# Third layer: sixteen result gathers issued one behind each closed tile

**Profile.** How to read it: one execution, slowest core, us unless ns; L and a number is a source line. 1 busy time by engine, 2 the same in 40 slices (tenths; PEclk the granted TensorE clock), 3 DMA queues, 4 the chain that set the end, 5 groups by cost and what they waited for, 6 DMA issues and landing times. The chain is left out here.

```text
span 1960.1 us, 44089 instructions
## 1 busy us (share of the span) xinstructions
PE 1693.6 (86%) x17561; PEld 815.6 (42%) x17561; DVE 1460.9 (75%) x2798; ACT 1137.4 (58%) x2246; POOL 284.2 (15%) x394
## 2 busy tenths in 40 slices
PE   4699999999999996789998797892679999999967
PEld 2222222232322223434444544782325555555546
DVE  5889999999999963675555607556879899999725
ACT  3278888888888884232222254452317777777744
POOL 0001000000000000000000345543012232111123
PEclk8789999999999998799998899996659999999988
DMA  4111111122111101124233259961511111111032
GB/s 137 38 48 63 61 52 50 51 80 63 56 51 33 27 11 43 65 50 110 88 91 139 81 174 324 304 187 32 189 47 30 32 37 36 34 32 31 8 89 81
DMA packets 78037, 154.52 MB, mean 79 GB/s; under 512 B 18684, under 2 KB 35964, under 8 KB 74136
## 3 DMA queue, kind: packets, MB, share of 16 engines
q1 hardware_dynamic: 63152, 121.57, 20.1%
q0 software_dynamic: 14384, 29.29, 4.8%
q10 hardware_dynamic: 296, 0.85, 0.1%
HBM read 102.23 MB, written 48.89 MB: 77 GB/s over the span
## 5 line engine op out<-in xcount | busy, mean ns | idle before, releaser
L785 ACT ACTIVATE heads_probs<-heads_pS 128x512 f32<-128x512 f32 (+3 forms) x1664 | 853.1, 572 | 213.9 <-PE heads_pS L664 205.6
L808 DVE TENSOR_REDUCE heads_run_max<-heads_pM 128x1 f32<-128x1024 f32 x512 | 598.7, 1218 | 50.4 <-PE heads_pM L686 47.9
L664 PE MATMUL heads_pS<-heads_qs,heads_ks 75*32 75x512 bf16 (+3 forms) x6656 | 601.8, 371 | 11.7 <-ACT heads_probs L785 8.7
L726 PE MATMUL heads_pO<-heads_probs,heads_vh 128*32 128x512 f32 (+2 forms) x3328 | 438.2, 570 | 3.2 <-ACT heads_probs L785 1.4
L664 PEld LDWEIGHTS heads_pS<-heads_qs,heads_ks 75*32 75x32 bf16 x6656 | 189.4, 95 | 305.1 <-ACT heads_probs L785 162.7
L664 PE MATMUL heads_pM<-heads_ks,heads_qs 72*32 72x512 bf16 (+3 forms) x2560 | 277.8, 368 | 11.2 <-DMA heads_qs<-k_parts_dram 8.9
L819 DVE TENSOR_REDUCE heads_run_max<-heads_pM 128x1 f32<-128x512 f32 x384 | 246.6, 683 | 17.2 <-PE heads_pM L664 13.7
L686 PE MATMUL heads_pM<-heads_ks,heads_qs 64*128 64x512 bf16 x512 | 183.1, 395 | 42.7 <-DVE heads_run_max L808 29.4
L572 POOL DMA_DIRECT2D k_head_out_dram<-heads_ot x120 | 62.4, 526 | 875.7 <-DVE heads_ot L842 644.7
L686 PE MATMUL heads_pM<-heads_kd,heads_qd 64*128 64x512 bf16 x512 | 183.1, 395 | 0.0
L664 PEld LDWEIGHTS heads_pM<-heads_ks,heads_qs 72*32 72x32 bf16 x2560 | 97.9, 97 | 109.1 <-DVE heads_run_max L819 37.1
(11 more groups left out here) (375 smaller groups left out, 2022.1 us busy)
## 6 DMA issues: line engine op xcount, KB each, us to landing
top_weights<-k_comb_dram SPq DMA_DIRECT2D x128, 128.0 KB, 3.0
second_w<-in_L_W_dram SPq DMA_DIRECT2D x12, 1024.0 KB, 11.3
k_hid_slots_dram<-k_zeros SPq DMA_DIRECT2D x8, 1152.0 KB, 4.7
k_h_slots_dram<-second_work SPq DMA_DIRECT2D x48, 192.0 KB, 2.7
second_work<-k_hid_slots_dram SPq DMA_DIRECT2D x48, 192.0 KB, 3.5
k_parts_dram<-proj_part SPq DMA_DIRECT2D x12, 512.0 KB, 4.0
heads_qs<-k_parts_dram SPq DMA_DIRECT2D x64, 96.0 KB
heads_ks<-k_parts_dram SPq DMA_DIRECT2D x60, 96.0 KB
```

Source lines behind the costliest of these rows:

```text
L664: mm = pe.matmul(out[cols, :], still[:, cols], moving, start=start, stop=stop)
L726: mm = pe.matmul(pO[k * 32:k * 32 + VW, int(second), o:BLK], vh[c][:, t, :], probs[u % 2][:, k * BLK + o:(k + 1) * BLK], start=first_chunk ...
L785: act.activation(probs[u % 2][:, k * BLK + c0 - b * BLK:(k + 1) * BLK], pS[:, slot, 0:c1 - c0], ACT.Exp)\
L808: dve.reduce_max(run_max[:, i, blocks[0][0] // 2:blocks[0][0] // 2 + 1], both.rearrange("p k c -> p (k c)"), AX.X).then_inc(taken, 2)
```

**Timings so far.**

| What | Value |
|---|---|
| median of 3 runs | 1968.07 us |
| the profiled execution | 1961.85 us, span 1960.1 us |
| TensorE (PE) busy | 1693.6 us, 86% of the span |
| VectorE (DVE) busy | 1460.9 us, 75% |
| ScalarE (ACT) busy | 1137.4 us, 58% |
| GpSimd (POOL) busy | 284.2 us, 15% |
| granted TensorE clock | 0.933 of full speed on average |
| 1290 to 1312 us of the trace | TensorE 21.39 of 22 us busy, DMA share 0.70 |
| 1312 to 1332 us | TensorE 19.45 of 20 us busy, DMA share 0.47 |
| 1332 to 1350 us | TensorE 5.15 of 18 us, VectorE 10.52, ScalarE 6.52 |

**Computes.**

```python
def moe_apply(x, combine, dispatch, W, b):
    disp = jnp.einsum('sec,sd->ecd', dispatch, x)
    h = jnp.einsum('ecd,edf->ecf', disp, W) + b[:, None, :]
    return jnp.einsum('sec,ecf->sf', combine, h)
...
def per_group(xf, lw, lb):
    combine, dispatch = top2_dispatch(xf, Wg, C)
    h = moe_apply(xf, combine, dispatch, W1, b1)
    h = layer_norm(h, lw, lb)
    h = jax.nn.relu(h)
    return moe_apply(h, combine, dispatch, W2, b2)
...
return layer_norm(out + x, ln_out_w, ln_out_b)
...
xn = _layernorm(x, axis=-1)
s = _L2_attn_ref(xn, L2_attn_W_qkv, L2_attn_b_qkv)
g = _silu(_L2_ffn_ref(xn, ...))
x = x + s * g
```

**Modification.** Each of the first half's sixteen gathers waits, before it is issued, until one more tile of the second half has been closed: the gather `2t + k` waits for the closed tile `24 + 2t + k` (counted from 0). The second half's gathers are as before.

```diff
             def gather_y(c):
                 for t in range(TPB * c, TPB * (c + 1)):
                     for k in range(2):
+                        if c < 2:
+
+                            pool.wait_ge(closed, E + 1 + 2 * t + k)
                         pool.indirect_dma_start(
                             out=y_got[k][:, t, :], out_offset=None, in_=K.y_slots[c // 2],
                             in_offset=bass.IndirectOffsetOnAxis(ap=K.slot_i[:, k, t:t + 1], axis=0))\
```

**Estimate beforehand.** A chain of TensorE, ScalarE and VectorE was taken to bound the stretch: the last gather 7.5 us later, 5.6 us slack used up, row maximum 1.9 us late. Likeliest 1969.7 us, 1.6 above 1968.07; range 1965.5 to 1973.5 us.

**Outcome.** The kernel needs nearly the same time, 0.25% more.

| | median of the runs | ratio to before, 95% interval |
|---|---|---|
| before | 1966.86 us (18 runs) | |
| after the change | 1971.37 us (17 runs) | 1.0025 [1.0016, 1.0033] |

The change makes the kernel 4.5 us slower; the interval stands for 3.1 to 6.5 us. The forecast was +1.6 us and a time of 1969.7 us, with a chance of 0.82 for a change within 0.2% and 0.13 for one slower than that. The measured ratio is 0.25% slower, with 0.2% inside its interval.

A forecast was written before the change was run, and what follows sets the result against it.

The forecast's parts named there:

- TensorE gains nothing: Second half's 24 tiles: TensorE waits for no load or gather, 1.27 us a tile, so moving gathers gives nothing back.
- the second half's gathers don't move: Second half's gathers still start at 1330.61 us, when the last store has landed, whatever the first sixteen do.
- the slack would be overrun: VectorE's 5.6 us idle ahead of the row maximum is used up, and the row maximum comes 1.9 us late.
- The issue time: First half's sixteenth gather waits for the sixteenth closed tile: 1317.4 instead of 1309.87 us, some 7.5 us later.
- The landing: VectorE's second block begins 4.4 us behind the last gather, as before the change, so at about 1321.8 us.
- the kinder case: Gathers land faster when spread out, as the eighth did in 3.4 us; the cost would be about 1 us.
- The way to a clear loss: Semaphore wake-ups add 0.2 us per GpSimd gather; last gather 3 us later still, row maximum slips 5 us; 1973 us.

**Why the prediction had the sign and the path right, and the size too small.**

**The main cause.** The change makes the kernel 4.5 us slower (ratio 1.0025, interval 1.0016 to 1.0033) because the last gather of the first half goes out 8.35 us later. VectorE combines the second block of tokens (block 1) only when that gather has landed, and this work now ends after TensorE's attention scores are ready. VectorE's program order puts the next attention row maximum behind block 1. Times are counted from VectorE's last row maximum before the second half's tiles. The next row maximum came 3.8 us later than before, and the layer's first gated residual 4.6 us later. The proof is in two shifts. With the same sixteen waits set four tiles earlier, the residual stood at 46.33 us against 46.32 in the kernel before, and the time was 1966.7 us against 1965.8. With the waits set three tiles later, the residual stood at 54.38 us against 50.93 with the change, and the kernel was 5.7 to 11.0 us slower than before.

**The forecast of the size.** The prediction put the cost at about 2 us, 1.6 in its forecast time, and 4.5 were measured. It gave 0.82 to a change within 0.2% and 0.13 to a slower one; the measured 0.25% lies just beyond, with 0.2% inside its interval. The forecast time of 1969.7 us is closer to the measured 1971.37 than the forecast change is, by luck: the median of 3 runs that it started from, 1968.07 us, was 1.2 us above the later median of 18.

**That TensorE gains nothing** from moving the gathers was right. Before the change it waited for no load or gather in the second half's 24 tiles. After it, the tiles took 0.67 us longer in the trace, 29.59 against 28.92 us, with one wait for a load that made the tenth tile 0.52 us late. The prediction had no term for this. TensorE's own path paid nothing for it, since VectorE was later still, but the gathers now wait for the tiles and took over a part of it.

**That the second half's gathers don't move** was right but for the 0.67 us of the tiles: the first of them started 36.52 us from the common point instead of 35.85. It still waits for the last store of results, for 12.1 us instead of 19.8, and nothing on the path waits for it.

**That the slack would be overrun** was right, and it was the step that gave the sign. The slack was the 5.6 us that VectorE idled between block 1 and the row maximum. The overrun was mis-sized: 1.9 us were forecast and 3.8 measured.
- The issue time: the sixteenth gather was put 7.5 us later, at the undelayed end of the sixteenth tile. It was 8.35 us later, 0.8 more. In the trace 0.52 us of this are the late tile, and 0.27 us lie between the tile's shown end and the gather. The late tile cost less than its 0.52 us: from the first gather on in a line, at 1.25 us each, the sixteenth would have gone out 0.3 us earlier than it did, by an estimate from these rows.
- The landing: 4.4 us from the last gather to the start of block 1 were taken over from the trace before, with 3.4 us as the kinder case. It took 5.5 us, 1.1 more. Spreading the gathers out didn't make them land faster, and they had not been bunched before either: they had gone out 1.25 us apart. After the change the first sixteen run beside the tiles' loads and stores, at a DMA share of 0.78, with a median of 4.1 us to land; the second half's gathers, at a share of 0.19, landed in 2.5 us. The Trainium skill, page "DMA: Bandwidth & Descriptors", section "Latency and other measured facts", says that access to memory in HBM takes longer under high load and that the fixed cost of a transfer shrinks with a lighter one. Between these two groups the trace agrees in direction; how the time divides inside the DMA path no run here shows. The extra 1.1 us are not explained by it: between the last gather and block 1 the DMA share was 0.85 before (4.4 us) and 0.75 after (5.5 us).

**A term was missing: TensorE's clock.** The prediction moved everything behind the row maximum by the same amount. But from the row maximum to the residual it took 13.22 us instead of 12.39, 0.83 us more. TensorE had stood idle for 3.65 us. It went on at the full clock for 0.6 us; then the granted clock was 0.50 of full speed, the lower of its levels of 2.4 and 1.2 GHz, until about 1341 us. Eight matmuls that had taken 1.16 us took 2.02. When the idle time was 5.12 us, with the waits three tiles later, the clock was at 0.50 from the first matmul on and the stretch took 13.82 us. With waits for block 1's gathers alone TensorE was idle for 2.66 us, the clock stayed at 1.00 and the stretch took 12.38. The Trainium skill, page "TensorE: Matmul & The Clock Gate", Part 1, states that "the default state is throttled, and activity releases the throttle"; the traces agree, as the clock came back only after TensorE had worked again.

So the sum of the stage is 1.9 + 0.8 + 1.1 + 0.8 = 4.6 us, as the trace has it. About 0.6 us came back by VectorE's first rotary product of the fourth layer, where the distance from the residual was 38.23 us instead of 38.85; 4.0 us are left, inside the measured 3.1 to 6.5.

**The way to a clear loss named in the prediction**, a wake-up of 0.2 us ahead of each gather, didn't come about. The gathers' idle times grew from 0.30 to 0.33 us at most but for one of 0.43, and with one wait ahead of the first gather in place of sixteen the residual still stood 4.4 us later than before. That kernel's own ratio, 1.0014 [1.0004, 1.0025], would not have settled it.

**What stays open:** why the last landing took longer in some traces. From the last gather to block 1 it was 4.4 us before, 5.5 with the change, 5.2 with one wait, but 4.5 with block 1's waits alone and 4.4 with all waits three tiles later. Neither the number of late gathers nor the DMA share in that stretch (0.85, 0.75, 0.75, 0.76 and 0.47 in the same order) sorts these. Open too is why at least one load of a tile came late in each trace in which block 1 was late, and in neither of the two in which it was early.

**What to carry to other kernels.**

Before transfers are held back to make room for others, look for the consumer's next duty in program order: the room is only the idle time ahead of that duty, here 5.6 us, and every microsecond beyond it is paid in full. Give the landing a range: the same last gather took 4.4 to 5.5 us here to reach its consumer, and that alone was over half of the overrun that had been forecast. A transfer that waits for an engine also inherits that engine's delays. Where a matmul chain waits for the late step, look for the clock as well: here 0.8 us came on top of 3.8.

**What the runs showed of the hardware.**

- Waits of GpSimd on a semaphore ahead of each indirect gather cost almost nothing: the gathers kept up with tiles of 1.27 us, and were 1.25 us apart in a line. The idle time ahead of one was 0.33 us instead of 0.30.
- After the change an indirect gather landed in 2.5 us (median of the recorded ones) at a DMA share of 0.19, and in 4.1 us at 0.78.
- After 2.66 us idle TensorE went on at the full clock; after 3.65 and 3.83 us the same stretch took 0.83 and 0.84 us longer, after 5.12 us 1.43 us longer. After 3.65 us idle the clock fell only 0.6 us after the work had begun again.
